# Record copies of 526 words, and the three-part split of two node stages moved to GpSimd

### What does this kernel compute?

```python
x = layernorm(x + L0(x, edges))          # attention over h = x @ W, scores s_src[src] + s_dst[dst]
x = layernorm(x + L1(x, edges, attr8))   # q = x@Wq+bq, k = x@Wk+bk, v = x@Wv+bv
    scores = einsum("ehd,ehd->eh", q[origin], k[dest]) * scale * attr8
    attn = softmax of scores over the edges of each origin
    out = segment_sum(attn * v[dest], origin) @ Wo + bo
x = layernorm(x + L2(x, edges))          # xl = x@Wl, xr = x@Wr; score = att . leaky_relu(xl[src] + xr[dst])
x = layernorm(x + L3(x, edges, weight, attr50))
```

### Which lines change?

It does two things. A copied run is now 526 words, which is 2 x 263, where it was 520; the flat source address replaces the row slice, the table gets two more rows at its end, and the reader takes the first 520 words. The number of copies per group is now rounded up to whole copies and no longer to whole sets of four: 17 where there were 20 (4, 4, 4, 4, 1). And in n2 and n3 VectorE only announces that `q` or `xr` is whole; GpSimd makes the three casts and two subtractions of each half, and VectorE waits, before it writes that buffer again two turns later, until GpSimd is through with it. In n3 the announcement stands before the remaining work on `tmp` and `own`.

```diff
-        self.copies = -(-TPC // (STEP * G))
-        self.tile_rec = dram("tile_rec", (self.copies * G * STEP, RUN * 4), I32)
+        self.copies = -(-TPC // G)
+        self.tile_rec = dram("tile_rec", (self.copies * G, RUN_WORDS), I32)
...
+RUN_WORDS = 2 * 263
...
-def copy_tiles(m, sp, row, step, copied):
+def copy_tiles(m, sp, row, first, n, copied):
...
-    for t in range(STEP):
-        sp.dma_start(m.tile_rec[bass.ds(step * STEP + t, 1), :],
-                     m.rec_rows[bass.ds(starts[t], RUN), :].rearrange("r c -> (r c)").unsqueeze(0)
-                     ).then_inc(copied, 16)
+    flat = m.rec_rows.rearrange("r c -> (r c)")
+    for t in range(n):
+        sp.dma_start(m.tile_rec[bass.ds(first + t, 1), :],
+                     flat[bass.ds(starts[t] * 4, RUN_WORDS)].unsqueeze(0)).then_inc(copied, 16)
...
-                    for n in range(m.copies):
-                        copy_tiles(m, sp, row, g * m.copies + n, copied)
+                    for n in range(0, m.copies, STEP):
+                        copy_tiles(m, sp, row, g * m.copies + n, min(STEP, m.copies - n), copied)
...
+            if thirds is not None:
+                own3, name_of_whole = thirds
+                @block.gpsimd
+                def _(pool):
+                    def turn(g, b):
+                        for h in range(2):
+                            hold(pool, whole_ready[h], g + 1, spare)
+                            whole = views[b][h].buf[name_of_whole]
+                            at = bass.ds(g * NB + HALF[h].start, views[b][h].NB)
+                            for n in range(3):
+                                if n:
+                                    hold(pool, third_done[h], g * 5 + 2 * n, spare)
+                                ins = pool.tensor_copy(own3[:, at, n, :], whole)
+                                ins.then_inc(third_done[h], 1)
+                                if n < 2:
+                                    hold(pool, third_done[h], g * 5 + 2 * n + 1, spare)
+                                    pool.tensor_tensor(whole, whole, own3[:, at, n, :], ALU.subtract
+                                                       ).then_inc(third_done[h], 1)
+                    by_pairs(pool, NI, turn)
...
+                    if thirds is not None:
+                        until(dve, third_done[h], (g - 1) * 5)
...
-        for n in range(3):
-            yield from v.link(v.dve.tensor_copy(own3[:, at, n, :], v.buf["q"]))
-            if n < 2:
-                yield from v.link(v.dve.tensor_tensor(v.buf["q"], v.buf["q"], own3[:, at, n, :], ALU.subtract))
+        v.whole_made()
...
         yield from link(dve.tensor_tensor(v.tmp, v.buf["xl"], v.buf["xr"], ALU.add))
+        v.whole_made()
...
-        for n in range(3):
-            yield from link(dve.tensor_copy(own3[:, at, n, :], v.buf["xr"]))
-            if n < 2:
-                yield from link(dve.tensor_tensor(v.buf["xr"], v.buf["xr"], own3[:, at, n, :], ALU.subtract))
```

More of the change, by code:

```diff
@@ L162, in __init__ @@
         self.tile_row = dram("tile_row", (TPC, 1), I32)
-        self.rec_rows = dram("rec_rows", (1 + T * P + RUN, 4), I32)
+        self.rec_rows = dram("rec_rows", (1 + T * P + RUN + 2, 4), I32)
         self.attr_rows = dram("attr_rows", (args["edge_attr_50"].shape[0], T * P + P))
         self.attr_moved = nc.alloc_semaphore("attr_moved")
-        self.copies = -(-TPC // (STEP * G))
-        self.tile_rec = dram("tile_rec", (self.copies * G * STEP, RUN * 4), I32)
+        self.copies = -(-TPC // G)
+        self.tile_rec = dram("tile_rec", (self.copies * G, RUN_WORDS), I32)
         self.place_rows = [dram(f"place_rows{w}", (TPC, P), BF16) for w in range(2)]
@@ L432, in _ @@
                           ).then_inc(ahead_ready, 1)
-def copy_tiles(m, sp, row, step, copied):
+def copy_tiles(m, sp, row, first, n, copied):
     _, starts = m.nc.values_load_multi_w_load_instructions(
-        row[0:1, bass.ds(step * STEP, STEP)], engines=(sp.engine,), min_val=0, max_val=m.E,
+        row[0:1, bass.ds(first, n)], engines=(sp.engine,), min_val=0, max_val=m.E,
         skip_runtime_bounds_check_because="padded_tiles clamps the starts")
-    for t in range(STEP):
-        sp.dma_start(m.tile_rec[bass.ds(step * STEP + t, 1), :],
-                     m.rec_rows[bass.ds(starts[t], RUN), :].rearrange("r c -> (r c)").unsqueeze(0)
-                     ).then_inc(copied, 16)
+    flat = m.rec_rows.rearrange("r c -> (r c)")
+    for t in range(n):
+        sp.dma_start(m.tile_rec[bass.ds(first + t, 1), :],
+                     flat[bass.ds(starts[t] * 4, RUN_WORDS)].unsqueeze(0)).then_inc(copied, 16)
 def natural_rows(m):
@@ L455, in natural_rows @@
         rows = s.sb("rows", [P, 2, P, 4], I32)
-        ends = s.sb("ends", [1, RUN + 1, 4], I32)
+        ends = s.sb("ends", [1, RUN + 3, 4], I32)
         pad = s.sb("pad", [m.attr_rows.shape[0], P])
@@ L485, in _ @@
                     sp.wait_ge(stored[b], 16 * sum(min(P, T - i * P) // CHUNKS for i in range(b, NS, 2)))
-                sp.dma_start(m.rec_rows[1 + m.E:1 + m.E + RUN, :].rearrange("r c -> (r c)").unsqueeze(0),
-                             ends[:, 1:RUN + 1, :].rearrange("o r c -> o (r c)")).then_inc(ends_out, 16)
+                sp.dma_start(m.rec_rows[1 + m.E:1 + m.E + RUN + 2, :].rearrange("r c -> (r c)").unsqueeze(0),
+                             ends[:, 1:RUN + 3, :].rearrange("o r c -> o (r c)")).then_inc(ends_out, 16)
                 sp.wait_ge(ends_out, 48)
@@ L511, in _ @@
                 ch.link(dve.memset(ends[:, 0:1, 1:2], LEAD))
-                dve.memset(ends[:, 1:RUN + 1, 1:2], TAIL).then_inc(ends_ready, 1)
+                dve.memset(ends[:, 1:RUN + 3, 1:2], TAIL).then_inc(ends_ready, 1)
                 dve.wait_ge(rec_in, 32)
@@ L632, in _ @@
                              allow_slow_non_contiguous=True).then_inc(moved, 16)
-                sp.dma_start(rec[:], m.tile_rec[0:TPC, :].rearrange("(i p) c -> p i c", p=P)).then_inc(moved, 16)
+                sp.dma_start(rec[:], m.tile_rec[0:TPC, 0:RUN * 4].rearrange("(i p) c -> p i c", p=P)).then_inc(moved, 16)
                 sp.wait_ge(rows_ready, 1)
@@ L801, in sort_by_src @@
         rec_out = s.sb("rec_out", [P, 2, CHUNKS, SREC], I32)
-        row = s.sb("row", [1, m.copies * G * STEP], I32)
+        row = s.sb("row", [1, m.copies * G], I32)
         row_clear, row_in, copied = s.sem("row_clear"), s.sem("row_in"), s.sem("copied")
@@ L831, in _ @@
                 pairs_ahead(sp, G, turn)
-                sp.wait_ge(copied, 16 * STEP * G * m.copies)
+                sp.wait_ge(copied, 16 * G * m.copies)
             @block.gpsimd
@@ L2214, in node_stage @@
 def node_stage(m, name, steps, products, asks=(), weights=(), rows=(), features=None,
-               turned_in=None, buffers=(), stores=(), also=(), acc=None):
+               turned_in=None, buffers=(), stores=(), also=(), acc=None, thirds=None):
     nc, NB, NI, ps = m.nc, m.NB, m.NI, m.ps
@@ L2229, in node_stage @@
             "chain", "given", "made", "asked", "answered", "done"))
+        whole_ready, third_done, spare = s.sems("whole_ready", 2), s.sems("third_done", 2), s.sem("spare")
         n_const = 16 * (len(weights) + len(rows))
@@ L2325, in ask, with whole_made @@
                         dve.wait_ge(answered[h], g * NASK + count["answered"])
+                    def whole_made():
+                        dve.sem_inc(whole_ready[h], 1)
                     v.dve, v.link, v.give, v.made, v.ask = dve, link, give, product_made, ask
+                    v.whole_made = whole_made
                     v.at = bass.ds(g * NB + HALF[h].start, v.NB)
@@ L2449, in attention_in @@
         yield from add_row(v, v.buf["q"], 2, v.row[0][:])
-        at = v.at
-        for n in range(3):
-            yield from v.link(v.dve.tensor_copy(own3[:, at, n, :], v.buf["q"]))
-            if n < 2:
-                yield from v.link(v.dve.tensor_tensor(v.buf["q"], v.buf["q"], own3[:, at, n, :], ALU.subtract))
+        v.whole_made()
         yield from v.made()
@@ L2460, in build @@
                acc=acc_of(D), features=a["x"], weights=[a["Wq"], a["Wk"], a["Wv"]],
-               rows=[a["bq"], a["bk"], a["bv"]], buffers=[("q", D), ("kv", 2 * D)],
+               rows=[a["bq"], a["bk"], a["bv"]], buffers=[("q", D), ("kv", 2 * D)], thirds=(own3, "q"),
                stores=[(m.x_now, 0, D, "y"), (m.t_kv, 0, 2 * D, "kv")])
@@ L2505, in build @@
                rows=[a["bo"], a["gamma"], a["beta"], a["att"]],
-               buffers=[("own", H), ("xl", D), ("xr", D)],
+               buffers=[("own", H), ("xl", D), ("xr", D)], thirds=(own3, "xr"),
                stores=[(m.x_now, 0, D, "y"), (m.t_xl, 0, D, "xl"), (m.t_own, 0, H, "own")])
```

### What did one profiled run look like?

The page is one execution under the profiler, slowest core; times in us unless marked ns, Lnnn a source line. Parts: engine busy times, 40 slices in busy tenths (PEclk is TensorE's granted clock), DMA queues, the critical chain, the costliest instruction groups (busy, mean ns, idle before and its releaser), DMA issues. The chain is left out here.

```text
span 17360.7 us, 346659 instructions
## 1 busy us (share of the span) xinstructions
PE 11206.4 (65%) x79557; PEld 9537.5 (55%) x79558; DVE 10129.7 (58%) x34846; ACT 3433.9 (20%) x9473; POOL 10297.3 (59%) x10474
## 2 busy tenths in 40 slices
PE   5644444426777766666467877735888872777774
PEld 4644434425666656666456766624766662555553
DVE  4566666653444455555666666676666667555555
ACT  0011111101111111111022222201222221333332
POOL 0056666637777767777356666603777760777771
PEclk6566666655555555555589999957999995788887
DMA  3200000021111133333444444512232233333333
GB/s 106 64 13 7 7 7 7 7 51 36 35 37 35 37 75 91 91 90 90 81 117 124 125 126 125 118 35 58 77 78 77 77 75 65 96 97 97 98 97 55
DMA packets 1393492, 1209.75 MB, mean 70 GB/s; under 512 B 510492, under 2 KB 1244992, under 8 KB 1391558
## 3 DMA queue, kind: packets, MB, share of 16 engines
q0 software_dynamic: 391168, 614.74, 15.6%
q1 hardware_dynamic: 778374, 491.75, 10.8%
q10 hardware_dynamic: 223808, 101.62, 2.1%
HBM read 1119.77 MB, written 134.17 MB: 72 GB/s over the span
## 5 line engine op out<-in xcount | busy, mean ns | idle before, releaser
L1148 POOL DMA_INDIRECT s_rows<-t_xl,s_rec x1760 | 1727.7, 982 | 1351.7 <-DMA s_rec<-src_slots 617.0
L1148 POOL DMA_INDIRECT s_rows<-t_kv,s_rec x1760 | 1721.1, 978 | 1125.9 <-issue 516.5
L841 POOL DMA_INDIRECT rec_by_src<-sort_rec_out,sort_pos_i x1664 | 1716.8, 1032 | 1085.8 <-ACT sort_rec_out L869 525.7
L2074 POOL DMA_INDIRECT s_rows<-t_h,s_idx x1760 | 1713.9, 974 | 966.3 <-issue 528.7
L1741 POOL DMA_INDIRECT s_rows<-t_ssrc,s_idx x1760 | 1691.9, 961 | 715.7 <-issue 535.4
L1524 POOL DMA_INDIRECT s_rows<-t_gat,s_rec x1760 | 1721.9, 978 | 597.8 <-issue 535.1
L1426 DVE TENSOR_TENSOR acc<-acc,ps 128x136 f32 (+1 forms) x3520 | 1050.6, 298 | 687.5 <-PE ps L1311 209.7
L1311 PE MATMUL ps<-s_msg,s_sel 128*128 128x136 f32 (+1 forms) x7040 | 1091.3, 299 | 370.8 <-DVE acc L1426 141.0
L901 PE MATMUL ps<-next_rank,sort_hiT 98*128 98x128 f32 x3328 | 626.6, 346 | 1021.0 <-ACT sort_hiT L855 1019.1
L1248 PE MATMUL ps<-s_hot,own 128*128 128x128 bf16 x10560 | 1251.0, 231 | 0.1
L1311 PEld LDWEIGHTS ps<-s_msg,s_sel 128*128 128x128 f32 x7040 | 921.0, 195 | 480.3 <-issue 290.7
(11 more groups left out here) (404 smaller groups left out, 25453.6 us busy)
## 6 DMA issues: line engine op xcount, KB each, us to landing
s_place<-place_rows SPq DMA_DIRECT2D x2200, 128.0 KB
s_attr<-attr_rows SPq DMA_DIRECT2D x1760, 25.0 KB
s_flags<-flag_rows SPq DMA_DIRECT2D x330, 128.0 KB
attr_rows<-in_edge_attr ACTq DMA_DIRECT2D x16, 2600.0 KB
tile_rec<-rec_rows SPq DMA_DIRECT2D x2080, 2.0 KB
s_rows<-t_ssrc,s_idx POOLq DMA_INDIRECT x1760
s_rows<-t_gat,s_rec POOLq DMA_INDIRECT x1760
s_rows<-t_kv,s_rec POOLq DMA_INDIRECT x1760
```

The lines of the kernel that those rows point to most:

```text
L841: pool.indirect_dma_start(out=m.rec_by_src, out_offset=bass.IndirectOffsetOnAxis(ap=pos_i[:, par, t:t + 1], axis=0), in_=rec_out[:, par, t ...
L1148: pool.indirect_dma_start(out=rows[:, i, t, :], out_offset=None, in_=table, in_offset=bass.IndirectOffsetOnAxis(ap=other, axis=0)).then_in ...
L2074: pool.indirect_dma_start(out=rows[:, i, t, :], out_offset=None, in_=m.t_h3, in_offset=bass.IndirectOffsetOnAxis(ap=idx[:, i // SLOTS, (i ...
```

### How fast was the old version?

| What | us |
|---|---|
| device time, median of 3 (17347.87 to 17368.61) | 17348.72 |
| profiled execution: its time / its span | 17363.06 / 17360.7 |
| busy in the span: PE / VectorE / GpSimd / ScalarE | 11206.4 / 10129.7 / 10297.3 / 3433.9 |
| sort loop, first to last copy (947.5 to 3722.3) | 2775 |
| VectorE busy in that stretch | 1879.3 |
| n2: first to last split (8496.2 to 8769.1) | 273 |
| n3: first to last split (11376.3 to 11902.3) | 526 |
| n3: casts and subtractions of the split, 8 and 6 per turn less trace gaps | 36.8 and 32.1 |
| n2, one turn: its 42 matmuls of q, k, v on PE | 5.79 |
| n2, one turn: split from its first cast to the last cast's end | 4.7 |

### What did the forecast say?

SyncE's queue was taken to pace the sort, with GpSimd the next bound at 21.8 us a group. The sum was 17349 - 510 (sort) - 115 (split) = 16724 us; predicted 16725 us, range 16590 to 16870 us.

### What happened to the run time?

Change in run time: -2.4%.

| | before | after |
|---|---|---|
| device time, median of 4 | 17352.57 (17347.87 to 17368.61) | 16938.39 (16923.85 to 16946.03) |
| span of the profiled execution | 17360.7 | 16942.4 |
| sort, first to last copy | 2775 | 2323 |
| sort, first copy to the load that opens the next stage | 2785 | 2338 |
| n2, a pair of turns (mean in its loop) | 41.35 | 38.77 |

The ratio is 0.9759, with a 95% interval of 0.9742 to 0.9776. The spans differ by 418 us. The sort, up to the load of the next stage, gave 447, and what lies ahead of it 12. A whole stage is counted on VectorE from its last addition in the edge pass before to its first instruction in the pass behind: n2 gave 23 and n3 took back 21, so the two together gave next to nothing.

The account below looks back on a forecast made before the run.

Parts of the forecast that it names:

- The sort's term: In the sort, a group falls from 26.7 to 21.8 us as SyncE's queue clears the path, saving 104 x 4.9 = 510 us.
- The rival: In the sort, two long pieces hold the queue 1.7 us a copy, adding 395 us: 17630 us; chance of slower 0.03.
- the next bound: In the sort, GpSimd's 16 scatters with issue take 21.4 us, plus 0.4 us for the turn: 21.8 us a group.
- The split's term: In n2 and n3, moving VectorE's split to GpSimd, off the path, saves 55 and 66 us, some 115 us together.

### Why was the prediction right and where it was wrong?

**The direction and the main cause were right.** The prediction held that SyncE's queue paces the sort, because the next group's weights stand behind the copies and ScalarE waited 1555.1 us for them. The sort, from its first copy to the load of the next stage, fell from 2785 to 2338 us, 447 us, which is more than the whole measured gain of 414 (17352.57 - 16938.39). With the copies changed alone and the split left on VectorE, the kernel came to 0.9742 of before, against 0.9759 for the whole change. So the cheaper passage of the copies through the queue is the cause of the outcome.

**The sort's term was 510 us and measured 447.** The prediction let the queue fall clear of the path, with GpSimd at 21.8 us a group as the bound, and took 104 times the difference to the queue's old 26.7 us. Neither half held as it stood.

The queue did not fall clear: its instructions take 22.41 us a group, without a wait. The prediction counted 17 copies per group; there are 18. It took 1.25 us as the price of a copy, which mixed 1.08 us for the copy with the load of start registers that each set of up to four copies needs. Worked out per group: 18 issues are shorter by 0.19 us (3.4 us), two copies of 1.08 us fall away (2.2 us), and the loads of registers cost 1.3 us more, since with 18 copies every odd group loads from a word that is no multiple of four, at 1.27 us in place of 0.70. That makes 4.3 us, and 26.76 - 22.41 is 4.35. With 18 copies of the old 520 words alone the kernel came only to 0.9955, and to 0.9893 once the registers were loaded from multiples of four; so the shorter issue is the larger share. The rival, that two long pieces per copy hold the queue longer, did not come: the issue took 0.61 us where it had taken 0.80.

The queue accounts for little of the missing 63 us, though. With the loads put right in the changed kernel the queue waited, and the sort still gave only 454 us, with no gain for the kernel beyond its interval. GpSimd as the next bound was right, but its price was set too low: 16 scatters of 1.06 us with 0.32 us of issue after each are 22.0 us a group, not 21.8, which is some 25 us in 104 groups. And the 2775 us that the prediction divided by 104 hold 27 us between the first copy and the first scatter (947.6 to 974.9), which a faster queue leaves as they are.

**The split's term was 115 us and measured next to nothing.** n2 gave 23 us and n3 took back 21. This is the step that failed most. The prediction let GpSimd's ten operations a turn run off the path at no cost to VectorE. They took about the 1 us each that it allowed (casts 0.5 to 1.2 us, subtractions 0.9 to 1.4), but two things stood against it.

The first is that VectorE's operations on SBUF took longer while GpSimd cast and subtracted. Those with two SBUF operands took 1.4 to 2.1 times as long in the mean: in n3 1.30 and 1.09 us where they had taken 0.62, in n2 0.97 and 0.87 us. The copy of the sums, with a single operand, was lengthened too, from 0.39 to 0.55 us in n2. A reduction with a single operand beside them kept its 0.61 us, and so did additions that read PSUM, at 0.62 us. With GpSimd's work left out and all else kept, the slowed operations took 0.62 and 0.39 us again, and a pair of turns fell from 38.8 to 34.2 us in n2 and from 78.5 to 71.7 in n3. The Trainium skill, page "SBUF — State Buffer", section "SBUF: two separate sides", says that VectorE and GpSimd share one pair of SBUF ports as an exclusive lock, and that a VectorE operation with two SBUF inputs is blocked by a GpSimd operation that reads SBUF and has the lock. By that rule the trace agrees: 1.15 us for two such operations became 2.52, with the casts and subtractions of GpSimd lying across them.

The second is where n3's loop came to lie. With the split gone its body has 275 instructions on VectorE, where it had 309, and it begins elsewhere in the program. At each of the five jumps back VectorE then stood 5.5 to 6.2 us, where it had stood 0.7, and 1.6 to 1.75 us more soon after, and the instruction queue moved 30 packets in n3, where it had moved 5. With idle instructions added so that each loop began at its old number, the wait went, a pair of turns in n3 fell from 85.3 to 78.5 us, and the kernel came to 0.9727 of before. The Trainium skill, page "Runtime: NRT & Kernel Launch", section "Instruction fetch mechanics", says that most engines keep two blocks of 256 instructions and that a taken branch to a place outside them waits for a fetch. That agrees with a wait that comes and goes with the place of a loop longer than one block; the runs show the wait and its cure, not the size of a block.

Without both effects n2 took 260 us in place of 307 and n3 519 in place of 578, together 107 us less than before, so the price that the forecast put on VectorE's own split (115 us) was about right, though it called VectorE nearly full where it was busy 235 of 290 us in n2 and 449 of 550 in n3. What it missed was the price of doing it elsewhere.

**The range.** It ended at 16870 us and the time was 16938. The sort fell 63 us short and the split 114 us. In the profiles the stages that were not changed took another 42 us more, which the sum put at nothing and no run explains, and what lies ahead of the sort took 12 less.

### What carries over to other kernels?

When a queue that issues DMAs never waits, its instructions are a bound: price them one by one from the timeline (issue, register loads, moves), since a smaller count can make another of them dearer. Then price the engine behind it in the same way, as it may stand only a few tenths of a microsecond a group behind. Work moved from VectorE to GpSimd is not free while both work on SBUF. Look which of VectorE's operations will run beside it: here those with two SBUF operands and the copies within SBUF grew longer, and reductions and additions from PSUM did not. After an edit that changes the length of a long loop, look at the time at its jump back and at the instruction queue's packets before blaming the edit.

### What did the runs show of the hardware that was not expected?

- The issue of a one-row copy from DRAM to DRAM took 0.80 us in 13 pieces of 160 bytes and 0.61 us in 2 pieces of 1,052 bytes, while a load of 128 rows of 512 bytes took 0.34 us on the same queue.
- A load of four registers from SBUF took 0.70 us from a multiple of four words and 1.27 us from a word two further on.
- At a jump back of n3's loop VectorE stood 0.7 us as the loop lay before, and 5.5 to 6.2 us as it came to lie.
- Beside GpSimd's casts and subtractions a copy of 128x544 f32 within SBUF took 0.83 to 1.11 us on VectorE, and 0.44 us without them.
